# Gate and weight sum applied when the attention's values are evicted, one residual added in PSUM, four weight lows in front of the norm

### What does this kernel compute?

```python
x = x + tanh(g_xattn) * xattn(layernorm(x), ctx)      # ctx: 1601 rows of 192
x = x + tanh(g_ffn) * ffn(layernorm(x))

def xattn(x, y):     # one softmax over all 1601 keys per token, D = 256
    q, k, v = x @ Wq + bq, y @ Wk + bk, y @ Wv + bv
    return softmax(q @ k.T / sqrt(32)) @ v @ Wo + bo

def ffn(x):          # two rounds
    for j in range(2):
        w = softmax over the top 2 of 6 of (x @ router_W[j] + router_b[j])
        h = x @ Wup[e] + bup[e];  h = silu(h @ Wg[e] + bg[e]) * h
        z = sum_e w[e] * (h @ Wdown[e] + bdown[e]) + two shared units of the same form
        x = rmsnorm(x + z) * norm_w[j]
    return x
```

### What was edited?

`values` multiplies both halves of `u` by `tanh(g)/sum` as it evicts them, so column 192 holds `tanh(g)`, which `gate_column` writes once. The sum goes to a small tensor of its own, and `inverse(0)` moves ahead of `values(0)`. For tile 0 `residual` is a plain addition. For tile 1 the addition is a float32 matmul of the identity with the input, on which the attention's output accumulates. The warm matmuls around tile 1's output product go from 3 to 1 and from 19 to 12. `BEFORE_NORM` goes from 5 to 4.

```diff
-BEFORE_NORM = 5
+BEFORE_NORM = 4
...
+        tsum = sb("tsum", [P, TILES])
...
-                if t == 0:
-                    dve.wait_ge(zeroed, 6)
-                nc.vector.tensor_scalar(weight_sum(t), rsum[:, one], rsum2[:, one], None, ALU.add).then_inc(sum_done, 1)
+                nc.vector.tensor_scalar(tsum[:, one], rsum[:, one], rsum2[:, one], None, ALU.add).then_inc(sum_done, 1)
...
-                nc.vector.reciprocal(rinv[:, one], weight_sum(t)).then_inc(inv_done, 1)
+                nc.vector.reciprocal(rinv[:, one], tsum[:, one]).then_inc(inv_done, 1)
...
+            def gate_column():
+                dve.wait_ge(zeroed, 6)
+                dve.wait_ge(tanh_done, 1)
+                nc.vector.tensor_copy(u32[:, :, SUM_COL:SUM_COL + 1], tanh_g[:, 0:1].unsqueeze(1).broadcast_to([P, TILES, 1])).then_inc(gate_set, 1)
+
             def values(t):
 
                 dve.wait_ge(u_mm, t + 1)
-                nc.vector.tensor_copy(u_low[:, t, 0:DC], ps[:, U_BANK[t], DC:2 * DC]).then_inc(u_part, 1)
+                dve.wait_ge(gate_done, t + 1)
+                nc.vector.tensor_scalar(u_low[:, t, 0:DC], ps[:, U_BANK[t], DC:2 * DC], scale_out[:, t:t + 1], None,
+                                        ALU.mult).then_inc(u_part, 1)
                 dve.wait_ge(u_part, t + 1)
-                nc.vector.tensor_tensor(u32[:, t, 0:DC], ps[:, U_BANK[t], 0:DC], u_low[:, t, 0:DC], ALU.add).then_inc(u_dve, 1)
+                nc.vector.scalar_tensor_tensor(out=u32[:, t, 0:DC], in0=ps[:, U_BANK[t], 0:DC], scalar=scale_out[:, t:t + 1],
+                                               in1=u_low[:, t, 0:DC], op0=ALU.mult, op1=ALU.add).then_inc(u_dve, 1)
...
                 dve.wait_ge(o_mm, t + 1)
-                dve.wait_ge(gate_done, t + 1)
-                nc.vector.scalar_tensor_tensor(out=attended(t), in0=attended(t), scalar=scale_out[:, t:t + 1],
-                                               in1=x_in[:, t, :], op0=ALU.mult, op1=ALU.add).then_inc(o_x2, 1)
-                dve.wait_ge(o_x2, t + 1)
+                if t == 0:
+                    nc.vector.tensor_tensor(attended(t), attended(t), x_in[:, t, :], ALU.add).then_inc(o_x2, 1)
+                    dve.wait_ge(o_x2, 1)
                 nc.vector.bn_stats(bn6[:, 1, t, :], attended(t)).then_inc(ln_st, 1)
...
             total(0)
+            inverse(0)
+            gate_column()
             values(0)
...
-            inverse(0)
             dve.wait_ge(wvo_act, 1)
...
+            def add_input(t):
+                pe.wait_ge(u_dve, 1)
+                nc.tensor.matmul(attended(t), ident[:], x_in[:, t, :], start=True, stop=False)
...
-                passes(attended(t), with_stationary_high(terms), start=True)
+                passes(attended(t), with_stationary_high(terms), start=(t == 0))
...
             attention_out(0)
             value_transposes(1)
-            keep_warm(WARM_GAP, SCORE[1][1])
+            add_input(1)
+            keep_warm(1, SCORE[1][1])
             attention_out(1)
-            keep_warm(WARM_NORM + WARM_GAP, SCORE[1][1])
+            keep_warm(WARM_NORM - 4, SCORE[1][1])
```

More of the change, by code:

```diff
@@ L308, in build @@
         t_mm, t_act, t_dve = (sem(n) for n in ("t_mm", "t_act", "t_dve"))
-        sum_done, inv_done, gate_done, u_part, u_mm, u_dve, uT_mm, uT_act, uT_dve, o_mm, o_x2, x2_kept = (sem(n) for n in (
-            "sum_done", "inv_done", "gate_done", "u_part", "u_mm", "u_dve", "uT_mm", "uT_act", "uT_dve", "o_mm", "o_x2", "x2_kept"))
+        sum_done, inv_done, gate_done, gate_set, u_part, u_mm, u_dve, uT_mm, uT_act, uT_dve, o_mm, o_x2, x2_kept = (sem(n) for n in (
+            "sum_done", "inv_done", "gate_done", "gate_set", "u_part", "u_mm", "u_dve", "uT_mm", "uT_act", "uT_dve", "o_mm", "o_x2", "x2_kept"))
         xT_mm, xs_act, xs_dve = (sem(n) for n in ("xT_mm", "xs_act", "xs_dve"))
@@ L735, in probs_low @@
                                         ALU.subtract).then_inc(t_dve, 1)
-            def weight_sum(t):
-                return u32[:, t, SUM_COL:SUM_COL + 1]
             def total(t):
@@ L1139, in value_transposes @@
                     pe.wait_ge(t_dve, 2)
+                    pe.wait_ge(gate_set, 1)
                 for c in range(C):
```

### Where does the old version spend its time?

The page is one execution under the profiler, slowest core; times in us unless marked ns, Lnnn a source line. Parts: engine busy times, 40 slices in busy tenths (PEclk is TensorE's granted clock), DMA queues, the critical chain, the costliest instruction groups (busy, mean ns, idle before and its releaser), DMA issues.

```text
span 116.2 us, 2326 instructions; the slowest of 8 cores (114.8 to 116.2 us)
## 1 busy us (share of the span) xinstructions
PE 109.4 (94%) x813; PEld 103.3 (89%) x813; DVE 83.8 (72%) x216; ACT 70.8 (61%) x158; POOL 47.3 (41%) x61
## 2 busy tenths in 40 slices
PE   5999999999999999999999999999999999999940
PEld 5556899899988999999999999969999999999930
DVE  0333999847778539969885889753896988588892
ACT  3304697996599767987766655323574754544530
POOL 7446209964098999997404307200000000000220
PEclk9999999999999999999999999999999999999999
DMA  2999989999999100000000000000000000000002
GB/s 74 219 248 238 317 273 265 241 262 310 291 343 323 49 3 0 0 0 6 0 0 0 6 0 0 0 3 0 6 0 0 0 0 6 3 0 0 0 0 90
DMA packets 7417, 10.38 MB, mean 89 GB/s; under 512 B 1111, under 2 KB 3822, under 8 KB 7406
## 3 DMA queue, kind: packets, MB, share of 16 engines
q1 hardware_dynamic: 7258, 10.23, 30.3%
q10 hardware_dynamic: 148, 0.02, 0.1%
HBM read 9.98 MB, written 0.26 MB: 88 GB/s over the span
## 4 chain that ended last, share of the span: by engine, by line
PE 72%; DVE 13%; ACT 4%; DMA 4%; issue 3%; POOLq 1%; SPq 0%; POOL 0%; ACTq 0%; DVEq 0%
PE ps L993 51%; PE ps L1127 4%; DMA wa<-w_att 4%; PE ps L1013 4%; PE ps L1114 3%; DVE yk L691 2%; PE ps L1131 2%; DVE yk L696 2%; DVE bmax L720 2%; PE ps L1036 2%; PE ps L1028 2%; PE ps L1070 1%; ACT prob L541 1%; ACT sg L609 1%; PE ps L1270 1%
## 5 line engine op out<-in xcount | busy, mean ns | idle before, releaser
L469 POOL TENSOR_TENSOR w_lo<-w_raw,w_hi 128x512 fp32r<-128x512 f32 x22 | 27.9, 1296 | 16.6 <-ACT w_hi L513 16.6
L838 DVE SCALAR_TENSOR_TENSOR h_lo<-ps,colp,h_hi 128x256 fp32r<-128x256 f32 x32 | 14.0, 478 | 9.0 <-ACT h_hi L601 8.9
L609 ACT ACTIVATE sg<-ps,colp 128x256 f32<-128x256 f32 x32 | 13.4, 471 | 7.2 <-PE ps L993 7.1
L601 ACT ACTIVATE h_hi<-ps,colp 128x256 fp32r<-128x256 f32 x32 | 13.4, 473 | 7.1 <-PE ps L993 6.7
L993 PE MATMUL ps<-h_hi,w_hi 128*128 128x256 f32 x64 | 16.9, 287 | 0.1
L993 PE MATMUL ps<-xT_hi,w_hi 128*128 128x256 f32 x64 | 17.0, 288 | 0.0
L993 PE MATMUL ps<-xT_hi,w_lo 128*128 128x256 f32 x64 | 16.7, 283 | 0.0
L993 PE MATMUL ps<-h_hi,w_lo 128*128 128x256 f32 x64 | 16.5, 280 | 0.0
L489 POOL TENSOR_TENSOR a_lo<-aa,a_hi 128x256 fp32r<-128x256 f32 x2 | 1.5, 740 | 33.5 <-ACT a_hi L620 33.4
L993 PE MATMUL ps<-w_hi,a_hi 128*128 128x256 f32 x56 | 14.5, 280 | 0.0
L993 PE MATMUL ps<-w_lo,a_hi 128*128 128x256 f32 x56 | 14.4, 280 | 0.0
(11 more groups left out here) (157 smaller groups left out, 242.1 us busy)
## 6 DMA issues: line engine op xcount, KB each, us to landing
w_raw<-w_ffn SPq DMA_DIRECT2D x22, 256.0 KB, 9.2
wa<-w_att SPq DMA_DIRECT2D x3, 256.0 KB, 7.3
y_raw<-ctxT SPq DMA_DIRECT2D x3, 200.0 KB, 7.1
yn_raw<-ctx SPq DMA_DIRECT2D x1, 576.0 KB, 9.0
yn_raw<-ctx SPq DMA_DIRECT2D x1, 384.0 KB, 9.4
wa<-w_att SPq DMA_DIRECT2D x1, 320.0 KB, 6.9
y_raw<-ctxB SPq DMA_DIRECT2D x3, 100.0 KB, 7.1
yn_raw<-ctx SPq DMA_DIRECT2D x1, 288.0 KB, 8.8
```

What stands on the lines that cost most here:

```text
L469: nc.gpsimd.tensor_tensor(w_lo[s][:, mat(m)], w_raw[s][:, mat(m)], f(w_hi[s][:, mat(m)]), ALU.subtract).then_inc(w_split_lo[s], 1)
L601: nc.scalar.activation(h_hi[:, n % 2, c, :], ps[:, H_BANKS[n % 3], c * TOK:c * TOK + TOK], ACT.Identity, bias=colp[:, BU + C * k + c:BU + ...
L609: nc.scalar.activation(sg[:, n % 2, c, :], ps[:, G_BANKS[n % 2], c * TOK:c * TOK + TOK], ACT.Silu, bias=colp[:, BG + C * k + c:BG + C * k ...
L838: nc.vector.scalar_tensor_tensor(out=h_lo[:, n % 2, c, :], in0=ps[:, H_BANKS[n % 3], c * TOK:c * TOK + TOK], scalar=colp[:, BU + C * k + c ...
```

### How fast was the old version?

| what | value |
|---|---|
| median of 3 runs | 117.83 us (117.63 to 118.06) |
| profiled execution's own time | 117.99 us |
| its span, slowest core | 116.2 us (cores 114.8 to 116.2) |
| granted TensorE clock | 0.994 to 1.000 of full speed |
| TensorE busy | 109.4 us, 94% |
| VectorE busy | 83.8 us, 72% |
| ScalarE busy | 70.8 us, 61% |
| GpSimd busy | 47.3 us, 41% |
| chain that ended last | PE 72%, DVE 13%, ACT 4%, DMA 4%, issue 3% |

### Did it help?

Run time went up by 0.56%.

| what | before | after |
|---|---|---|
| median of 5 runs | 117.83 us (117.59 to 118.06) | 118.51 us (118.13 to 118.77) |
| ratio | | 1.0056, 95% interval 1.0028 to 1.0083 |
| profiled execution's own time | 117.99 us | 118.69 us |
| its span, slowest core | 116.2 us | 116.9 us |
| granted TensorE clock | 0.994 to 1.000 | 0.991 to 1.000 |

The kernel became 0.68 us slower, where 0.3 us faster was forecast. In the experiments further down a few executions were slowed by the chip and not by the kernel: the medians are of all executions, the ratios of the undisturbed ones alone, so the two can differ a little.

The account below looks back on a forecast made before the run. Bound: one chain of all engines waiting for each other, from the last value product to the units' first products, with TensorE almost gapless behind it. 0.12 us paid, 0.42 gained: 117.83 - 0.30 = 117.5 us, range 117.15 to 118.0.

Parts of the forecast that it names:

- Evictions with a scale: Both evictions of the values: the scaled form takes an estimated 0.06 us more each, 0.12 us in front of the second transposes.
- a gap of 1.97 us on VectorE: Tile 0, behind TensorE's transposes: the 0.12 us and the moved inverse were said to fall into this idle time.
- The input's float32 matmul: Tile 1's chain: about 0.22 us, with one warm matmul replacing three warm ones (0.36 us), so costing nothing.
- Tile 1's variance and GpSimd's first root: Before the norm: variance ready 0.41 us earlier, norm ending near 38.37 instead of 38.78, root near 36.0 rather than 36.76.
- Seven fewer warm matmuls: TensorE before the first input transposes: at 0.12 us each, they put those transposes near 37.75, 0.7 us earlier.
- ScalarE's six casts: Weight casts (3.23 us) before the copy of the input transposes: copy at 38.39 instead of 38.69, units starting 0.30 us earlier.
- the stretch: From the last value product (33.46 us) to the units' first products (39.96 us): what it gains reaches the end.
- The delayed low: GpSimd's low moved behind the norm: some 0.85 us later, but GpSimd idles 2.3 us before a later low; no cost.
- The strongest way to the other side: First round: GpSimd's lows, 0.85 us later, hold TensorE at a weight, less the 0.3, some 118.4 us; slower given 0.10.

### Why was the prediction wrong?

The change made the kernel slower by 0.68 us (118.51 against 117.83, ratio 1.0056, interval 1.0028 to 1.0083). **The cause is the one constant that puts four instead of five of GpSimd's weight lows in front of the norm.** (A weight low is GpSimd's subtraction of 128x512 elements that makes the low part of a weight matrix.) The fifth low moves behind the norm, so the burst of lows in the first round is one longer and ends at 55.39 us instead of 54.53, while VectorE's cast of the router's weights, 24 columns from SBUF to SBUF, comes at 53.89 instead of 54.27. The cast does not end before the low beside it does. Before, it met the last 0.26 us of one and took 0.30; now it waits for the rest of one low and a whole further one and takes 1.53. Behind it the low part of the shared unit's activations ends at 57.02 instead of 56.15. TensorE's next product overwrites the PSUM bank that this low part is made from. TensorE comes to it 0.39 us earlier than before and had only 0.23 us in hand there, so the product begins 1.03 us later behind the transposes in front of it (0.87 + 0.39 - 0.23), and the first round takes 1.03 us more. The gap that the profile shows on TensorE is 0.79 us of this; the rest is an overlap with the transposes that is lost. Made alone in the kernel before, that constant cost 0.88 us (118.84 against 117.96). Taken back in the changed kernel, it left a gain of 0.32 us (117.64 against 117.96).

The Trainium skill, page "SBUF — State Buffer", section "Who interferes with whom", states it as a lock: a VectorE instruction with two SBUF inputs, or a copy or cast in a two-port mode, shares GpSimd's way into SBUF, and the one that comes second is blocked for the whole instruction of the first. The traces agree that the two exclude each other: the cast ended 0.02 to 0.04 us behind a low, on all eight cores before and on seven after. On the eighth, where the cast slipped in between two lows (0.29 us), the subtraction behind it, with both inputs in SBUF, took 1.21 us instead of 0.17, until the next low ended. They differ on the order: the cast began 0.24 us before the further low could, and that low still went first. No row names the mode in which the cast ran. With the same weights read from PSUM, while the lows lay as in the changed kernel, the operations on them took 0.16 to 0.18 us and the kernel 117.46 us against 117.86.

Point by point:

- *Evictions with a scale cost 0.06 us more each, 0.12 in all.* Right: both took 0.42 us instead of 0.36. For tile 0 nothing was lost, as forecast, though not for the reason given. The prediction laid the 0.12 us into a gap of 1.97 us on VectorE, but that gap lies in front of the eviction and can take in the moved inverse, not a longer eviction behind it. What took that in is TensorE, which was still busy with 13 transposes of probabilities and came to the values' transposes 0.35 us after the values were ready (0.47 before).
- *The input's float32 matmul is free.* Right: it took about 0.25 us, forecast 0.22. Both it and the one warm matmul behind it have begun before ScalarE's copy of the transposed values ends, and the output product begins 0.05 us behind that copy, as before.
- *Tile 1's variance and GpSimd's first root come earlier.* Right: the root at 36.11 us instead of 36.76, forecast near 36.0; the second normalisation ends at 38.40 instead of 38.78, forecast 38.37.
- *Seven fewer warm matmuls put the first input transposes near 37.75, 0.7 us earlier.* They began at 37.71, 0.56 us earlier than at 38.27, for now they wait for the first tile's normalisation, which ends at 37.66.
- *ScalarE's six casts keep part of this back, 0.30 us remain.* The mechanism was right: the chain runs through those casts. The size was low: the stretch shrank by 0.41 us, for the sum had the copy begin behind the casts' recorded end, and it begins 0.10 us before it (38.32 against 38.42).
- *The delayed low costs nothing, for GpSimd idles 2.3 us later and TensorE waits for no low.* **This is the step that failed: the term put at nothing measured 1.03 us.** Both facts hold: GpSimd still idles 2.31 us, and the chain after shows no product of the first round waiting for its weights. What the step looked at was who reads the low. What it left out was who runs beside it: the row of the cast in the kernel before, 0.30 us for 24 columns where the same cast in the second round took 0.18, already showed a collision, and the 0.86 us by which the burst's end moved was weighed against a time reserve of GpSimd alone.
- *The strongest way to the other side is GpSimd's queue holding TensorE at a weight, some 118.4 us.* It had the right engine and nearly the time, by another road: TensorE was held by VectorE, which GpSimd held. That the times lie close is luck: the road named there adds 0.85 and takes off 0.30, what happened adds 1.03 and takes off 0.41.

Of the 0.41 us won in the stretch, 0.14 need the fifth low moved behind the norm: with five lows in front the stretch took 6.20 us instead of 6.06, and the chain ran through GpSimd's lows and first root. Which single edit in the attention's part brings the other 0.27 was not tried.

### What carries over to other kernels?

Before you move a long GpSimd instruction in time, list the VectorE instructions that will run beside it in its new place, those that copy SBUF to SBUF or read two SBUF tensors above all, and follow what hangs on each; the consumers of its result are only half of the question. When a gap on TensorE has no releaser in the profile, read the program for what the next instruction overwrites, and look there for an instruction that is several times longer than its twin elsewhere. A small tensor on such a path can be read from PSUM instead, which here took it out of the collision for 0.16 us of VectorE.

### What did the runs show of the hardware?

A VectorE cast of 24 columns took 0.18 us with GpSimd idle (and also when it met only the last 0.13 us of a subtraction), 0.27 to 0.30 us when it met the end of a GpSimd subtraction of 512 columns (1.26 us apiece in a burst) and 1.50 to 1.56 us when it met one and then another. It did not get in between the two on any core of the kernel with four lows alone, nor of the changed kernel's eight except on one, where the next instruction was then held for 1.21 us. A stop on TensorE that the profile records as 0.79 us cost 1.03: without it the next product begins 0.24 us before the recorded end of the transposes in front of it. The 18 matmuls behind the stop ran as fast as without it (2.22 us from the first one's start to the next unlike product's, 2.19 before). The product that overwrites the bank began 0.10 to 0.11 us behind the end of VectorE's reading it, on each of the 16 cores that had the stop.
